# The last fc2 products of the second output half by token halves, and output rows added in parts

### What is the reference?

```python
ll, lh, hl, hh = _haar_dwt2(x)
ll_up = _interp_linear_last(ll, c)
h = gelu(einsum('bfc,hc->bfh', ll_up, fc1_w) + fc1_b)   # hidden 2048
ll_new = einsum('bfh,oh->bfo', h, fc2_w) + fc2_b         # 256 outputs
return _haar_idwt2(ll_new, lh, hl, hh)
# t = t + ffn(layernorm(t)), written back as (16, 512, 32, 32)
```

### What does the change do?

The products of output half m = 1 with the last eight hidden tiles (i = 24 to 31) are no longer run in their turn. They are kept until the m = 0 products are done (two of them, first token half only, go ahead of the last m = 0 product). They are run by token halves of 256 columns into two banks of their own. Tiles 28 to 31 get buffers of their own for the high and low part, so that tiles 24 to 27 stay. VectorE adds the bank of m = 1 as it stands after tile 23 (eight of the second image's 16 tiles) to rows 2 and 3 early, at i = 29 and 30, and then each token half of these rows when its bank is full.

```diff
+DEFERRED, LATE, FILL, PART_ROWS = 2 * G - 2 * RING, 2 * G - RING, 2 * G - 2 * RING + 2, (29, 30)
...
+        def hidden_at(i):
+            r = i % RING
+            if i < LATE:
+                return h_hi[:, r, :], h_lo[:, r, :]
+            return late_hi[:, r, :], late_lo[:, r, :]
+        end_bank = [ring[1][:, h, 0:T2 // 2] for h in range(2)]
...
-                if i >= RING:
+                if RING <= i < LATE:
                     act.wait_ge(h_used.sem, i - RING + 1)
-                copy(h_hi[:, i % RING, :], hbank[i % RING]).then_inc(h_hi_r.sem, 1)
+                copy(hidden_at(i)[0], hbank[i % RING]).then_inc(h_hi_r.sem, 1)
...
+            def add_out(j, bank, ts):
+                n = ts.stop - ts.start
+                row = xb[:, 1, j, 2 * ts.start:2 * ts.stop].rearrange("p (t s) -> p t s", s=2)
+                return stt(row, bank.unsqueeze(2).broadcast_to((P, n, 2)), 0.5, row, ALU.mult, ALU.add)
+
+            def kept_part(j):
+                dve.wait_ge(h_used.sem, DEFERRED)
+                dve.wait_ge(z_base, j + 1)
+                add_out(j, obank[1][1], slice(0, T2)).then_inc(row_parted, 1)
+
             def result(j):
-                m = j // 2
-                dve.wait_ge(o_done, m + 1)
+                dve.wait_ge(o_done, 1)
                 dve.wait_ge(z_base, j + 1)
...
+                add_out(j, obank[1][0], slice(0, T2)).then_inc(z_r[1], 1)
+
+            def result_part(j, h):
+                dve.wait_ge(o_done, 2 + h)
+                dve.wait_ge(row_parted, j - 1)
+                return add_out(j, end_bank[h], slice(h * T2 // 2, h * T2 // 2 + T2 // 2))
...
+                if i in PART_ROWS:
+                    kept_part(2 + PART_ROWS.index(i))
-            for j in range(J):
+            for j in range(2):
                 result(j)
+            for j in range(2, J):
+                result_part(j, 0)
+            for j in range(2, J):
+                result_part(j, 1).then_inc(z_r[1], 1)
...
+            def fc2_end(i, h):
+                g, ts = i % G, slice(h * T2 // 2, h * T2 // 2 + T2 // 2)
+                pe.wait_ge(h_lo_r.sem, i + 1)
+                pe.wait_ge(merged, MT)
+                hi, lo = hidden_at(i)
+                return split3(nc, end_bank[h], w2_hi[:, g, P:2 * P], w2_lo[:, g, P:2 * P], hi[:, ts], lo[:, ts],
+                              i == DEFERRED, i == 2 * G - 1)
...
                 if i >= LAG and i < 2 * G - 1:
-                    for m in range(MT):
-                        last = fc2(i - LAG, m)
-                    last.then_inc(h_used.sem, 1)
-
-            for m in range(MT):
-                for i in range(2 * G - 1 - LAG, 2 * G):
-                    last = fc2(i, m)
+                    fc2(i - LAG, 0)
+                    if i - LAG < DEFERRED:
+                        fc2(i - LAG, 1).then_inc(h_used.sem, 1)
+
+            for i in range(2 * G - 1 - LAG, 2 * G - 1):
+                fc2(i, 0)
+            for i in range(DEFERRED, FILL):
+                fc2_end(i, 0)
+            fc2(2 * G - 1, 0).then_inc(o_done, 1)
+            for h in range(2):
+                for i in range(DEFERRED if h else FILL, 2 * G):
+                    last = fc2_end(i, h)
                 last.then_inc(o_done, 1)
```

More of the change, by code:

```diff
@@ L142, in program @@
     out_dram = out.rearrange("b (p j) n -> b p j n", j=J)
-    base, loads, attn, mlp = ExitStack(), ExitStack(), ExitStack(), ExitStack()
+    base, loads, attn, mlp, end = ExitStack(), ExitStack(), ExitStack(), ExitStack(), ExitStack()
     def tensors(ctx):
@@ L223, in program @@
             w1_hi = sb("w1_hi", [P, MT, HID], F32R)
+        with end:
+            sb = tensors(end)
+            sb("skip_to_sum1", [P, 3, MT, HID])
+            late_hi = sb("late_h_hi", [P, RING, T2], F32R)
+            late_lo = sb("late_h_lo", [P, RING, T2], F32R)
         mt_hi, mt_lo = mt[:, 0], mt[:, 1]
@@ L384, in program @@
         h_used = cnt("h_used", G)
-        o_done = sem("last_out_full")
+        o_done, row_parted = sem("last_out_full"), sem("row_part_added")
         z_r = [sem(f"z_ready{b}") for b in range(B)]
@@ L1196, in hidden_low @@
                 dve.wait_ge(h_hi_r.sem, i + 1)
-                if i >= RING:
+                if RING <= i < LATE:
                     dve.wait_ge(h_used.sem, i - RING + 1)
-                tt(h_lo[:, i % RING, :], hbank[i % RING], h_hi[:, i % RING, :].bitcast(F32),
-                   ALU.subtract).then_inc(h_lo_r.sem, 1)
+                hi, lo = hidden_at(i)
+                tt(lo, hbank[i % RING], hi.bitcast(F32), ALU.subtract).then_inc(h_lo_r.sem, 1)
             def merge(m):
@@ L1207, in merge @@
                     ALU.add).then_inc(merged, 1)
+            def add_out(j, bank, ts):
[6 more added lines that the diff above has]
+                add_out(j, obank[1][1], slice(0, T2)).then_inc(row_parted, 1)
             def result(j):
-                m = j // 2
-                dve.wait_ge(o_done, m + 1)
+                dve.wait_ge(o_done, 1)
                 dve.wait_ge(z_base, j + 1)
-                row = xb[:, 1, j, :].rearrange("p (t s) -> p t s", s=2)
-                stt(row, obank[1][m].unsqueeze(2).broadcast_to((P, T2, 2)), 0.5, row, ALU.mult,
-                    ALU.add).then_inc(z_r[1], 1)
+                add_out(j, obank[1][0], slice(0, T2)).then_inc(z_r[1], 1)
[3 more added lines that the diff above has]
+                return add_out(j, end_bank[h], slice(h * T2 // 2, h * T2 // 2 + T2 // 2))
             for t in range(2):
@@ L1646, in fc2 @@
                 ms = slice(m * P, m * P + P)
-                last = split3(nc, obank[b][m], w2_hi[:, g, ms], w2_lo[:, g, ms], h_hi[:, i % RING, :],
-                              h_lo[:, i % RING, :], g == 0, g == G - 1)
-                return last
+                hi, lo = hidden_at(i)
+                return split3(nc, obank[b][m], w2_hi[:, g, ms], w2_lo[:, g, ms], hi, lo, g == 0,
+                              g == G - 1 or m == 1 and i == DEFERRED - 1)
+            def fc2_end(i, h):
+                g, ts = i % G, slice(h * T2 // 2, h * T2 // 2 + T2 // 2)
+                pe.wait_ge(h_lo_r.sem, i + 1)
+                pe.wait_ge(merged, MT)
+                hi, lo = hidden_at(i)
+                return split3(nc, end_bank[h], w2_hi[:, g, P:2 * P], w2_lo[:, g, P:2 * P], hi[:, ts], lo[:, ts],
+                              i == DEFERRED, i == 2 * G - 1)
             for i in range(2 * G):
```

### Where does the old version spend its time?

One profiled execution on the slowest core, in us unless ns is written; L12 is line 12 of the kernel. 1 busy time (PEld: TensorE's weight loads), 2 busy tenths in 40 slices (PEclk: granted clock), 3 DMA queues, 4 the chain that ended last, 5 costly groups with the idle time before them and its releaser, 6 DMA issues.

```text
span 308.0 us, 3655 instructions; the slowest of 8 cores (303.4 to 308.0 us)
## 1 busy us (share of the span) xinstructions
PE 293.4 (95%) x1338; PEld 187.3 (61%) x1338; DVE 225.2 (73%) x299; ACT 172.4 (56%) x240; POOL 170.5 (55%) x92
## 2 busy tenths in 40 slices
PE   6999899999999999999999999999799999999991
PEld 6744334444636866444444457788687878888871
DVE  0389999964989888765779828999999499622234
ACT  1247878685867601445545365735787967444430
POOL 0076849899971730899773140646454907992000
PEclk9999999999999999999999999999999999999998
DMA  6933677499040549341100403700000000033007
GB/s 84 333 136 65 189 218 161 69 308 354 9 136 0 150 85 236 105 44 34 34 2 0 136 3 151 255 3 2 0 0 0 2 0 1 2 136 137 1 0 272
DMA packets 25394, 29.68 MB, mean 96 GB/s; under 512 B 18464, under 2 KB 18592, under 8 KB 24480
## 3 DMA queue, kind: packets, MB, share of 16 engines
q1 hardware_dynamic: 25376, 29.45, 33.8%
HBM read 21.05 MB, written 4.19 MB: 82 GB/s over the span
## 4 chain that ended last, share of the span: by engine, by line
PE 72%; DVE 15%; ACT 4%; DMA 2%; issue 2%; POOL 2%; DVEq 1%; SPq 0%; POOLq 0%
PE ring L111 19%; PE ring L112 19%; PE ring L113 19%; DMA centred<-in_x 2%; PE qv_bank L111 2%; PE qv_bank L113 2%; PE qv_bank L112 2%; DVE w L1120 2%; PE ring L1443 2%; PE ring L1490 1%; DVE k_max L1074 1%; DVE centred L1026 1%; PE norm_bank L111 1%; DVE q_max L1088 1%; PE norm_bank L113 1%
## 5 line engine op out<-in xcount | busy, mean ns | idle before, releaser
L1199 DVE TENSOR_TENSOR h_lo<-ring,h_hi 128x512 fp32r<-128x512 f32 x32 | 21.8, 686 | 25.8 <-PE qv_bank L113 18.3
L839 ACT ACTIVATE ring<-ring,fc1b 128x512 f32<-128x512 f32 x32 | 21.1, 658 | 27.2 <-PE ring L113 27.2
L1120 DVE SCALAR_TENSOR_TENSOR w<-fc_staged,interp_taps,w 128x512 f32<-128x512 f32 x24 | 28.9, 1204 | 0.6
L111 PE MATMUL ring<-ek_hi,mt 128*128 128x512 f32 x64 | 25.6, 400 | 0.3 <-DVE ek_lo L1151 0.3
L113 PE MATMUL ring<-ek_hi,mt 128*128 128x512 f32 x64 | 24.9, 390 | 0.0
L112 PE MATMUL ring<-ek_lo,mt 128*128 128x512 f32 x64 | 24.9, 390 | 0.0
L111 PE MATMUL ring<-ll_hi,w_hi 128*128 128x512 f32 x64 | 24.9, 389 | 0.0
L112 PE MATMUL ring<-ll_lo,w_hi 128*128 128x512 f32 x64 | 24.9, 389 | 0.0
L113 PE MATMUL ring<-ll_hi,w_lo 128*128 128x512 f32 x64 | 24.9, 389 | 0.0
L111 PE MATMUL ring<-xn_hi,wq_hi 128*128 128x512 f16 x64 | 24.3, 380 | 0.6 <-ACT e_tmp L753 0.6
L519 POOL TENSOR_TENSOR ek_lo<-e_tmp,ek_hi 128x1024 fp32r<-128x1024 f32 x6 | 14.1, 2356 | 18.5 <-ACT ek_hi L671 18.5
(11 more groups left out here) (241 smaller groups left out, 808.7 us busy)
## 6 DMA issues: line engine op xcount, KB each, us to landing
fc_staged<-in_fc_rows SPq DMA_DIRECT2D x8, 1024.0 KB, 6.4
tokens<-in_x SPq DMA_DIRECT2D x2, 2048.0 KB, 13.3
out_dram<-tokens SPq DMA_DIRECT2D x8, 512.0 KB, 3.2
w<-in_fc_t SPq DMA_DIRECT2D x1, 2048.0 KB, 8.2
centred<-in_x SPq DMA_DIRECT2D x1, 1024.0 KB, 10.8
staged<-in_wqkv_t SPq DMA_DIRECT2D x1, 1024.0 KB, 12.7
staged_v<-in_wqkv_t SPq DMA_DIRECT2D x1, 1024.0 KB, 5.3
wp<-in_wproj_t SPq DMA_DIRECT2D x1, 1024.0 KB, 6.7
```

The source lines that it names most:

```text
L111: nc.tensor.matmul(out, a_hi, b_hi, start=start, stop=False, skip_group_check=skip)
L839: nc.scalar.activation(hbank[i % RING], hbank[i % RING], ACT.Gelu, bias=fc1b[:, g:g + 1]).then_inc(h_act.sem, 1)
L1120: stt(to, fc1_st[:, u % 2, i, :], coef[:, m, i:i + 1], to, ALU.mult, ALU.add).then_inc(tap, 1)
L1199: tt(h_lo[:, i % RING, :], hbank[i % RING], h_hi[:, i % RING, :].bitcast(F32), ALU.subtract).then_inc(h_lo_r.sem, 1)
```

### How long did it take before?

| | |
|---|---|
| time, median of 3 | 308.54 us (308.25 to 308.62) |
| profiled execution, its own time | 309.81 us |
| its span, slowest core (7) | 308.0 us; the cores 303.4 to 308.0 |
| TensorE busy | 293.4 us (95%) |
| VectorE, ScalarE, GpSimd busy | 225.2, 172.4, 170.5 us |
| low part of the hidden tile (L1199), 32 times | 21.8 us busy, 25.8 us idle before them |
| granted TensorE clock, core 7 | 0.997 |

### Faster or slower?

New time over old: 0.9958, so close to no change.

With the change the kernel takes 307.13 us (median of 5 runs, 306.75 to 307.47) where the kernel before took 308.54 us (308.0 to 308.76, 5 runs beside them). The ratio is 0.9958, 95% interval 0.9944 to 0.9973, which is 1.3 us less. Measured once more later, the ratio was 0.9953 (0.9937 to 0.9969). Ratios, and the gains worked out from them, are estimates over all the runs compared and not the quotient of two medians; they leave out three executions (334.95, 337.16 and 348.79 us) in which some cores ran at a lower granted clock.

A forecast was written before the change was run, and what follows sets the result against it. The prediction took TensorE, then a serial tail of adds, with stores pressing on the end; TensorE 0.15 us earlier and adds -1.05 us, stores ending near 306.1 instead of 307.1, summed to -1.1 us: 307.4 us, range 306.6 to 309.2.

The forecast's parts named there:

- two bounds: At the end: TensorE 0.15 us earlier with adds 1.05 us less; stores ending near 306.1 instead of 307.1 us.
- Pace of the halves: TensorE's 256-column matmuls: 0.12 us each, 48 replacing 24 of 0.228 us, +0.3 us in all.
- The rival: TensorE's f32r weight load not hidden behind 256 columns: halves at 0.19 us, 3.4 us more, about 310.6 us; slower 0.17.
- End of TensorE: TensorE before the serial tail: idle filled, about -0.45 us, halves +0.3 us, so it ends 0.15 us earlier.
- Adds: VectorE behind TensorE: two half-row adds of about 0.65 us each instead of two whole ones, -1.05 us.
- The two early adds: VectorE before the tail: they fall into its idle time and cost nothing.
- Stores: Last two rows, ready 0.65 us apart: 1.05 MB, about 3 us at 340 GB/s, ending near 306.1 instead of 307.1 us.

### Why was the prediction right, and where its terms were off?

The forecast was 307.4 us, a gain of 1.1 us, from less VectorE work and less store work behind TensorE's last product. The kernel took 307.13 us, a gain of 1.3 us by the ratio 0.9958. The forecast had two bounds close together, 1.2 us less by TensorE and the adds and about 1.0 less by the stores, and went between them. The trace has 1.13 us for the first, and the stores took none of it back on the median core.

**Main cause.** The last add to the output ends 1.13 us earlier, counted from a matmul that both kernels share (19.49 us instead of 20.62), and on the median core the way from there to the end is as long as before (4.05 and 4.08 us). Where the last add did not end earlier, with only four products kept, nothing was gained (ratio 1.0018). The 1.13 us have two parts. Keeping the products back alone, with whole columns, ended the last add 0.38 us earlier (20.24 us) and gave a ratio of 0.9981 (0.9962 to 1.0); the idle of TensorE before the last hidden tile was filled. The token halves give the other 0.75 us: two adds of 512 elements (1.29 us) stand behind the last product instead of two of 1024 (2.35 us), 1.06 us less, of which the halves take back 0.3 us on TensorE. These parts are read from the traces; in the times the intervals of the two kernels overlap.

**Pace of the halves, right.** The forecast took 0.12 us for a matmul of 256 columns although its weight load was recorded with 0.19 us. The trace after shows 0.120 us over 42 of them, with loads that are still recorded with 0.19 us. The clue was the step between two starts of weight loads after an idle, 0.11 us, not their recorded length. Trainium skill, "TensorE: Matmul & The Clock Gate", section "LDWEIGHTS (loading the stationary operand)", gives a load time of columns / 1.2 ns, an estimate of 107 ns for 128 columns; the step of 0.11 us agrees with it. The rival, halves at 0.19 us and a kernel of 310.6 us, did not come about (its own 3.4 us on top of 307.4 make 310.8).

**End of TensorE, too hopeful.** The forecast gave 0.45 us for the filled idle and took 0.3 us for the halves, together 0.15 us earlier. The last matmul started 0.03 us later, and since a half streams 0.12 us and not 0.228, TensorE ended 0.08 us earlier. The idle was read off the weight load's wait of 0.49 us, which is not what TensorE lost. The matmuls of that stretch in the kernel before:

```profile
297.66 0.39 PE L113 MATMUL norm_bank<-h_hi,w_lo 128*128 128x512 f32 x1
298.12 0.50 PE L111 MATMUL norm_bank<-h_hi,w_hi 128*128 128x512 f32 x1
298.46 0.39 PE L112 MATMUL norm_bank<-h_lo,w_hi 128*128 128x512 f32 x1
```

Two steps, from 297.66 to 298.46 us, take 0.80 us where two at the usual 0.228 take 0.46, so 0.34 us were lost there and not 0.45.

**Adds, right.** The forecast was 1.05 us less; 2.35 against 1.29 us is 1.06. The two early adds of 1.22 us fell into idle time: the low part of the next tile began as soon as ScalarE had the high part ready.

**Stores, right that they bind, wrong on the rate.** The forecast counted the last two rows as one stream of 1.05 MB at some 340 GB/s. With the store of row 2 left out the changed kernel took 306.16 us, ratio 0.9921 against 0.9958 with it, so that store costs about 1.1 us: the last two rows do share the way to memory. But there is no one rate. On core 4 of the changed kernel the stores ran at about 400 GB/s and the core ended 3.99 us after its last add; on cores 0 and 1 they ran in part at 184 to 256 GB/s and needed 5.62 and 5.64 us. The time is that of the slowest core, so the long case can set it. It does not always: in the profiled execution of the kernel before, core 7 had the longest span with only 3.79 us behind its last add, because it reached the shared matmul 3.1 us later in its span than any other core.

**Why eight products are kept.** With four kept, by the same halves, VectorE's adds behind the first output half ran in one row of 4.75 us with no pause, the last one ended where it did in the kernel before (20.63 and 20.62 us), and the ratio was 1.0018 (0.9998 to 1.0037). The forecast did not work this out; without it the halves gained nothing.

**What stays open.** The share that earlier stores of rows 0 and 1 have in the gain. Leaving these stores out of the kernel before gave a ratio of 0.9979 (0.9959 to 0.9999), about 0.65 us, so some of what the change gains can come from them. With eight products kept and whole columns, which also stores rows 0 and 1 early, the core spans averaged 0.9 us less than before (margin 0.3), although the last add ended only 0.38 us earlier. Against it, behind the last add the median core of the change shows no gain, and the changed kernel's worst cores were longer there (5.64 and 5.99 us against 4.49 in one execution of the kernel before; without its stores of rows 0 and 1 that kernel had 5.52). One profiled execution of each does not settle it.

### What carries over to other kernels?

What stands behind the last matmul is a serial tail; here 1.13 us less of it up to the last add went with a gain of 1.3 us. Add what is ready to each output row before, and let the last products fill only the bank that the last small adds read. Keep back enough products to cover the adds that come before them, or VectorE's row of adds takes the place of TensorE and the gain is nil, as with four here. After that look at the stores: two rows that became ready 0.65 us apart shared one way to memory here, and the first of them cost 1.1 us.

### What did the hardware show beyond the forecast?

Store rates fell in pairs of cores. In the changed kernel cores 0 and 1 needed 5.62 and 5.64 us from last add to end and the other six 3.82 to 4.41 us; in its repetition cores 6 and 7 needed 5.99 and 5.96 us and the others 3.92 to 4.38. The other kernels show the same: with whole columns cores 0, 1, 6 and 7 needed 5.13 to 5.31 us and the other four 3.26 to 3.72, and with four products kept cores 2 to 5 needed 6.75 to 6.80 and the others 4.62 to 5.47. Below is the DMA traffic of the repetition from 290 to 306 us in 40 slices, first of core 0, which stored the last rows at 389 to 430 GB/s, and then of core 6, in part at 195 to 215:

```profile
GB/s 0 0 0 0 0 0 41 0 0 0 0 287 430 369 410 410 410 307 0 0 0 0 174 420 399 410 389 430 389 10 0 0 0 0 0 0 0 0 0 0
```
```profile
GB/s 0 0 0 0 0 0 0 0 0 0 41 0 225 379 379 225 215 195 276 358 215 102 31 164 399 399 266 215 195 317 358 215 82 21 10 0 0 0 0 0
```

That the two cores of a pair collided when they stored at the same moment is an inference: no run moved one core's stores against its neighbour's. Trainium skill, "HBM Reference", section "Specifications (TRN2)", states that two cores of a pair share a memory domain and that each gets about 358 GB/s with both streaming. The pairing agrees with these traces. If both cores of a pair stored in the slow slices, the rate does not agree, 184 to 256 GB/s on a core here, and the measurement decides; that both did is part of the inference.
